# GAT edge sums in float32: one matmul a tile in place of three on bfloat16 parts

**Profiler page.** How to read it: one execution, slowest core, us unless ns; L and a number is a source line. 1 busy time by engine, 2 the same in 40 slices (tenths; PEclk the granted TensorE clock), 3 DMA queues, 4 the chain that set the end, 5 groups by cost and what they waited for, 6 DMA issues and landing times. The chain is left out here.

```text
span 8835.4 us, 165314 instructions
## 1 busy us (share of the span) xinstructions
PE 6998.5 (79%) x43242; PEld 4823.8 (55%) x43242; DVE 5077.3 (57%) x15650; ACT 2368.7 (27%) x7592; POOL 5712.6 (65%) x6581
## 2 busy tenths in 40 slices
PE   7458849999999967499999977888854999999562
PEld 3332238888888845366666643333323566665562
DVE  8226757777777744343443433444444777776897
ACT  0000016666666622122222210000001222221562
POOL 1777777776777757677777403777752777777562
PEclk9786559999999978799999986655655999999555
DMA  1410027776777743210101002333351222223114
GB/s 44 160 51 16 4 53 174 175 178 171 178 174 177 172 134 75 64 22 21 22 21 22 21 20 63 102 102 101 102 69 34 46 46 48 44 47 45 34 36 156
DMA packets 765479, 712.83 MB, mean 81 GB/s; under 512 B 500179, under 2 KB 632025, under 8 KB 764734
## 3 DMA queue, kind: packets, MB, share of 16 engines
q0 software_dynamic: 229760, 393.62, 19.4%
q1 hardware_dynamic: 535358, 314.92, 13.0%
HBM read 509.19 MB, written 141.14 MB: 74 GB/s over the span
## 5 line engine op out<-in xcount | busy, mean ns | idle before, releaser
L822 POOL DMA_INDIRECT sum_conv_ring<-conv_rows,keep_src x880 | 864.6, 982 | 718.5 <-ACTq L1486 436.7
L1927 POOL DMA_INDIRECT edge_rows_ring<-router_rows,gat_source x1072 | 1040.8, 971 | 326.5 <-issue 326.5
L437 POOL DMA_INDIRECT gat_edges_by_dst<-by_gat_pay,by_gat_slot x1024 | 992.2, 969 | 334.2 <-issue 311.9
L1507 PE MATMUL sum_conv_sum<-sum_conv_ring,sum_conv_mine 128*128 128x256 f32 x1760 | 941.3, 652 | 224.5 <-DMA sum_conv_ring<-conv_rows,keep_src 122.0
L822 POOL DMA_INDIRECT attend_kv<-kv_rows,keep_src x880 | 846.8, 962 | 393.8 <-issue 226.0
L437 POOL DMA_INDIRECT edges_by_dst<-by_dst_pay,by_dst_slot x782 | 799.3, 1022 | 238.3 <-issue 238.3
L2079 DVE TENSOR_REDUCE edge_rows_least<-edge_rows_s 128x4 f32<-128x512 f32 x1072 | 735.4, 688 | 376.3 <-PE edge_rows_s L1984 370.1
L952 PE MATMUL attend_v<-attend_kv,attend_probT 128*128 128x65 f32 x7040 | 893.4, 271 | 0.0
L952 PEld LDWEIGHTS attend_v<-attend_kv,attend_probT 128*128 128x128 f32 x7040 | 865.8, 194 | 0.0
L1507 PEld LDWEIGHTS sum_conv_sum<-sum_conv_ring,sum_conv_mine 128*128 128x128 f32 x1760 | 420.7, 293 | 745.1 <-issue 490.4
L1531 DVE TENSOR_TENSOR conv_sums<-conv_sums,sum_conv_sum 128x256 f32 x880 | 369.8, 420 | 496.2 <-PE sum_conv_sum L1507 472.8
(11 more groups left out here) (437 smaller groups left out, 14256.4 us busy)
## 6 DMA issues: line engine op xcount, KB each, us to landing
attend_qs<-attend_qT SPq DMA_DIRECT2D x1760, 32.0 KB
attributes_by_src<-empty_attr_slots SPq DMA_DIRECT2D x56, 487.5 KB, 16.2
attribute_sums_ring<-attributes_by_src SPq DMA_DIRECT2D x105, 260.0 KB
combine_y<-expert_rows SPq DMA_DIRECT2D x7, 3584.0 KB
edge_rows_ring<-router_rows,gat_source POOLq DMA_INDIRECT x1072
edge_rows<-edge_rows_ring SPq DMA_DIRECT2D x134, 128.0 KB
edge_sums_edge<-edge_rows SPq DMA_DIRECT2D x134, 128.0 KB
gat_edges_by_dst<-by_gat_pay,by_gat_slot POOLq DMA_INDIRECT x1024
```

Of the source, the lines that this page charges most:

```text
L437: pool.indirect_dma_start(self.out, bass.IndirectOffsetOnAxis(self.slot_row[:, c:c + 1], 0), rows, None).then_inc(self.landed[k % 2], 16)
L822: pool.indirect_dma_start(ring[:, t % RING, :], None, rows_dram, bass.IndirectOffsetOnAxis(source[:, t:t + 1], 0)).then_inc(gathered[t % R ...
L1507: nc.tensor.matmul(p_sum[u % 4][:, 0:width], mine[:, u, :], ring[:, u, 0:width], start=True, stop=True).then_inc(multiplied, 1)
L1927: pool.indirect_dma_start(ring[:, b % DEEP, k, :], None, table_dram, bass.IndirectOffsetOnAxis(source[:, t:t + 1], 0)).then_inc(arrived[b ...
```

**Starting point.**

| what | value |
|---|---|
| median of 3 runs | 8838.35 us (8835.98 to 8842.37) |
| profiled execution, its own time | 8837.43 us |
| its span | 8835.4 us |
| marks of `edge_sums` (L2347), first and last start | 8195.0 and 8681.7 us |
| 8400 to 8500 us: busy PE, DVE, ACT, POOL | 63.23, 91.49, 65.98, 60.86 us |
| 8400 to 8500 us: granted TensorE clock | 0.50 |
| four operations of the split (L2374, L2376, L2378, L2380), mean of one | 244, 326, 244, 326 ns |
| marks (L2347), mean of one 128x512 to bfloat16 | 688 ns |
| marks of another stage (L1523), mean of one 128x512 to float32 | 692 ns |
| bounds spread (L2301): starts of two batches in a row | 8216.79 and 8220.32 us |

**Task.**

```python
src = jnp.concatenate([edge_index[0], loops])
dst = jnp.concatenate([edge_index[1], loops])
a_src = (h * att_src).sum(-1)
a_dst = (h * att_dst).sum(-1)
e = jax.nn.leaky_relu(a_src[src] + a_dst[dst], negative_slope=0.2)
e_max = jax.ops.segment_max(e, dst, num_segments=M)
ee = jnp.exp(e - e_max[dst])
denom = jax.ops.segment_sum(ee, dst, num_segments=M)
alpha = ee / (denom[dst] + 1e-16)
msg = h[src] * alpha[:, :, None]
agg = jax.ops.segment_sum(msg, dst, num_segments=M).reshape(M, HEADS * NUM_EXPERTS) + b_gat
```

**Modification.** The marks `mine` and the messages go into TensorE as float32. The split in three bfloat16 parts, four VectorE operations a batch, is gone, and with it the buffers `left` and `split`; each tile has one matmul of 128x20 in place of three. The marks are now transposed as float32, into float32 PSUM tiles. The buffer waits on `sent` count one operation a batch; `weigh`, which writes `msg`, waits for the matmuls of two batches before.

```diff
-        mine = a.sb("mine", [P, DEEP, UNROLL, P], BF16)
+        mine = a.sb("mine", [P, DEEP, UNROLL, P])
...
-        left = a.sb("left", [P, 2, UNROLL, KEPT])
-        split = a.sb("split", [P, 2, 3, UNROLL, KEPT], BF16)
...
-        p_t = [a.ps(f"t{i}", [P, 512], BF16) for i in range(4)]
+        p_t = [a.ps(f"t{i}", [P, 512]) for i in range(4)]
...
-                wait(sp, sent, b * 5 - (DEEP - 1) * 5)
+                wait(sp, sent, b - (DEEP - 1))
...
-                pe.wait_ge(sent, b * 5 + 5)
+                pe.wait_ge(sent, b + 1)
                 wait(pe, taken, b - 1)
                 for k in range(UNROLL):
-                    for i in range(3):
-                        mm = nc.tensor.matmul(p_a[u % 2][:, k * KEPT:(k + 1) * KEPT], mine[:, u, k, :],
-                                              split[:, u % 2, i, k, :], start=(i == 0), stop=(i == 2))
+                    mm = nc.tensor.matmul(p_a[u % 2][:, k * KEPT:(k + 1) * KEPT], mine[:, u, k, :],
+                                          msg[:, u % 2, k, :], start=True, stop=True)
...
                         mm = nc.tensor.transpose(p_t[u % 2 * 2 + half][:, k % 4 * P:k % 4 * P + P], mine[:, u, k, :],
-                                                 c["ident_bf"][:])
+                                                 c["ident"][:])
...
-                wait(act, sent, b * 5 - 5)
+                wait(act, multiplied, b - 1)
...
-                m, rest = msg[:, u % 2, :, :], left[:, u % 2, :, :]
-                v.wait_ge(sent, b * 5 + 1)
-                nc.vector.tensor_scalar(split[:, u % 2, 0, :, :], m, 1.0, None, ALU.mult).then_inc(sent, 1)
-                v.wait_ge(sent, b * 5 + 2)
-                nc.vector.tensor_tensor(rest, m, split[:, u % 2, 0, :, :], ALU.subtract).then_inc(sent, 1)
-                v.wait_ge(sent, b * 5 + 3)
-                nc.vector.tensor_scalar(split[:, u % 2, 1, :, :], rest, 1.0, None, ALU.mult).then_inc(sent, 1)
-                v.wait_ge(sent, b * 5 + 4)
-                nc.vector.tensor_tensor(split[:, u % 2, 2, :, :], rest, split[:, u % 2, 1, :, :], ALU.subtract).then_inc(sent, 1)
```

**Effect.** The kernel now needs 3.6% more time.

| what | before | after |
|---|---|---|
| median | 8840.35 us (8835.98 to 8842.37, 4 runs) | 9161.56 us (9157.6 to 9165.3, 4 runs) |
| ratio after to before | | 1.0364, 95% interval 1.0346 to 1.0382 |
| profiled execution, its own time | 8837.43 us | 9161.15 us |
| its span | 8835.4 us | 9159.1 us |
| matmuls of the sums, first to last start | 8207.3 to 8690.8 us | 8208.2 to 9016.3 us |

The loss lies in `edge_sums` alone: its sums began within a microsecond of the same time and took 808.1 us in place of 483.5 from first to last, 324.6 us more, and the two profiled spans differ by 323.7 us. The windows view, with the length of the stretch, busy time (and instructions) of TensorE, its weight loads, VectorE, ScalarE and GpSimd, the granted clock, the DMA share and GB/s, gives for the kernel before

What follows compares the result with a forecast made beforehand. The prediction took the TensorE and ScalarE ring as the bound, growing from 3.53 to 4.45 us: 134 x 0.92 = 123 us more, 8960 us at clock 0.50. A partly higher clock made it 8925 us, between 8805 and 8970.

Steps and rivals of the forecast that it cites:

- VectorE doesn't set the batch: In the batch loop of `edge_sums`: taking the split, 1.14 us, off VectorE gives nothing while the TensorE and ScalarE loop stays.
- the ring of spread, transposes, ScalarE's copy and ScalarE's bounds: Loop of TensorE and ScalarE in each batch: the fetched bounds release the next spread; 3.53 us before, 4.45 us forecast after.
- The forecast's 2.4 us for VectorE's batch without the split: VectorE's work a batch was to shrink to some 2.4 us once the split was gone.
- float32 marks cost VectorE no more: Writing the marks on VectorE was to cost the same in float32: 692 against 688 ns.
- eight float32 transposes take 1.9 us: Turning the marks on TensorE: about 0.24 us each at clock 0.50, 1.9 us for eight in place of 1.01.
- the eight sums are eight matmuls of 0.22 us, 1.75 us: Sums on TensorE: eight float32 matmuls a batch at the router's 0.22 us, 1.75 us where 24 bfloat16 ones took 0.84.
- its own 8960 us: Whole kernel at clock 0.50 all through: 134 batches cost 0.92 us more each, 123 us, giving 8960 us.
- TensorE at 4.3 us: TensorE's work alone in a batch: 0.65 + 1.9 + 1.75 = 4.3 us.
- a nearly full TensorE may be granted the upper clock for part of the time: TensorE's clock: upper level for a fifth to a third of the time, so 80 to 100 us more, 8925 us.
- The rival of a clock at 1.00 and 8800 us: Clock stays at 1.00: loop some 3.25 us, 0.28 us a batch saved, 8800 us; chance of faster 0.18.

**Why the direction was right and the size far off.**

The kernel went from 8840 to 9162 us; forecast were 8925 us, between 8805 and 8970. The main cause of the 321 us is TensorE's work: each of the eight float32 products a batch is two loads and two matmuls of 0.20 us, so the sums take 3.27 us of TensorE a batch where 24 bfloat16 matmuls took 0.84. Together with float32 transposes that take twice as long as bfloat16 ones, and a wait that the slow sums put on the marks, a batch takes 6.11 us in place of 3.5 to 3.7 (over the whole stage 6.08 on average, against 3.64), 134 times.

- **That VectorE doesn't set the batch, so taking the split off it gives nothing: right, and shown.** With three of the split's four operations left out before the change, and TensorE's work untouched, VectorE's busy time fell from 91 to 69 us of 100 and the kernel took 8836 us against 8843 (ratio 0.9985 to 1.0006). What set the batch was the ring of spread, transposes, ScalarE's copy and ScalarE's bounds. The forecast's 2.4 us for VectorE's batch without the split was a little high, as it took VectorE for full: its busy time in the kernel after is 2.2 us a batch (36.51 us in 100). Nothing hung on it.
- **That float32 marks cost VectorE no more: right.** 694 ns (median) after, 686 before.
- **That eight float32 transposes take 1.9 us and lengthen the ring to 4.45 us: right.** With the transposes alone in float32, and 24 bfloat16 matmuls a batch on one part of each message, the batch took 4.56 us and the kernel 8959 us; forecast for the ring alone at clock 0.50 were 8960 us. That these times agree so closely is in part luck: the ring is 4.56 us and not 4.45, but a batch before was 3.64 us on average and not the 3.53 of the one that the forecast read, and the two slips cancel in the difference.
- **That the eight sums are eight matmuls of 0.22 us, 1.75 us: wrong, and this is the step that failed.** The time of one record was right (16 loads in 3.54 us are 0.22 us each, counted as the forecast did; from the first sum to the next spread they are 0.20), the number of records was not: a float32 product has two. The sums are 3.27 us. The forecast's own source held the fact: in the router's part the program issues one product for each turned tile, and 28 matmul records stand beside 14 transposes; the forecast divided by 28 as if each were a whole product. With the sums in float32r, which has one record a product and the same bytes, the sums took 1.83 us and the kernel 8960 us: 201.5 us of the 321 hang on the second record. Of the 237 us by which the forecast was too low these are the greater part; the other 35 are what it took off its own 8960 us for a higher clock.
- **That TensorE at 4.3 us is just hidden by the ring at 4.45: wrong as a consequence.** TensorE's real work is 0.83 + 1.56 + 3.27 = 5.66 us, and the limit moved from the ring to TensorE. From there on every term of TensorE counts in full: the transposes, put back to bfloat16 with marks of their own, gave back 169 us (8993 us), which are 0.83 us of transposes a batch and the 0.45 us of the wait in the next point.
- **A wait that the forecast didn't have.** Marks of batch b are written into the buffer that the sums of batch b-4 read, and those end just before the spread that precedes the transposes of batch b. While TensorE waited for the ring this cost nothing; now the transposes wait 0.45 us for the marks. With six sets of buffers the wait was gone and the kernel took 9102 us, 60 us less.
- **That a nearly full TensorE may be granted the upper clock for part of the time: wrong.** It is busy for 95 us in 100 and the clock stays at 0.50; with six sets of buffers it is busy for 100 in 100, and still 0.50. The rows of another stage, a convolution with TensorE busy for 84% and a mean clock of 0.54, did not carry over to this mix of short matmuls and transposes. Nor did they give the share that the forecast used: a mean of 0.54 between the levels 0.50 and 1.00 is 8% of the time at the upper one, and the 0.58 and 0.61 of the stretches before and after it are 16 and 22%, where the forecast took a fifth to a third. By its own prices of 123 us more at 0.50 and 38 less at 1.00 a fifth to a third gives 70 to 90 us, and not the 80 to 100 that it wrote. The rival of a clock at 1.00 and 8800 us falls with it.

The gains of the single runs don't add up to 321 us, and shouldn't. The wait is counted in more than one of them: it goes with the bfloat16 transposes and with the shorter sums too. And what sets the batch changes: without the wait it is TensorE's 5.66 us, with bfloat16 transposes TensorE's 4.83, and without the second record the ring's 4.56. Per batch the kernel after has 5.66 us of TensorE plus the wait of 0.45, against a ring of 3.64 on average before.

The Trainium skill says in "TensorE: Matmul & The Clock Gate", section "Weight-path perf modes — Fast Weight Load (FWL) and DoubleRow", that fast weight load is on for 128 columns of weights unless they are float32, and that it pays where the moving side is short. The trace fits the first part: a load of 128x128 with a short matmul behind it goes by every 0.035 us in bfloat16 (24 in 0.84 us) and every 0.20 us in float32 (16 in 3.27 us), both at clock 0.50. It doesn't prove it, as the matmuls differ in type too, and no run here shows the second part.

**What to carry to other kernels.**

Before counting float32 matmuls, compare the number of records of such a line with the products that the program issues: here it was two for each, while a transpose had one, and three bfloat16 products of 20 columns (0.105 us) beat one of float32 (0.41 us) by a factor of nearly four. Don't expect a short moving side to make a float32 record cheap: here, at clock 0.50, the record took 0.20 us with 20 moving columns (the sums) as with 128 (the transposes). That the weight load is what costs this time would fit, but no run here separates the load from its matmul. An engine at 91% isn't the limit by that alone: follow what releases each step round the loop. Then add the loop up again with the new terms for every engine, and look at which buffers come free later than before.

**What the runs showed of the hardware that was not expected.**

- TensorE busy for 95 to 100 us of 100, with float32 loads, short matmuls and transposes, was granted 0.50 in every stretch of the stage's some 800 us.
- A float32r product of 128x128 by 128x20 has one load and one matmul (8 loads in 1.83 us, 0.23 us each) where a float32 one has two (16 loads in 3.54 us, 0.22 us each and 0.44 us a product). Its single load takes as long as one of the two (median 333 ns in both kernels), so the gain comes from their number.
- At clock 0.50 a float32 record went by every 0.20 us with 20 moving columns (16 in 3.27 us) and with 128 (8 transposes in 1.56 us). In bfloat16 it was 0.035 us with 20 (24 in 0.84 us) and 0.09 us with 128 (8 transposes in 0.73 us).
